# Neighbour aggregation as three split-precision passes from the fifth batch on, in a four-layer graph network

**Profile.** One profiled execution on the slowest core, in us unless ns is written; L12 is line 12 of the kernel. 1 busy time (PEld: TensorE's weight loads), 2 busy tenths in 40 slices (PEclk: granted clock), 3 DMA queues, 4 the chain that ended last, 5 costly groups with the idle time before them and its releaser, 6 DMA issues.

```text
span 803.1 us, 15607 instructions
## 1 busy us (share of the span) xinstructions
PE 777.5 (97%) x4629; PEld 623.2 (78%) x4629; DVE 627.5 (78%) x1859; ACT 461.9 (58%) x909; POOL 418.9 (52%) x505
## 2 busy tenths in 40 slices
PE   9899999999999999999999998989999999999995
PEld 7779889888788788798798787868767767666662
DVE  4768768769768768768768777597899999578995
ACT  2354454454454544444454454257999997488883
POOL 1454445345336335345344344261877776259996
PEclk9999999999999999999999999999999999999998
DMA  8021130230230230230330300063524334334422
GB/s 277 13 78 53 55 105 34 70 104 24 81 104 13 91 104 9 95 104 0 104 98 7 104 26 1 27 231 119 191 92 117 99 97 144 96 103 133 143 79 67
DMA packets 50867, 70.20 MB, mean 87 GB/s; under 512 B 3793, under 2 KB 22033, under 8 KB 50705
## 3 DMA queue, kind: packets, MB, share of 16 engines
q1 hardware_dynamic: 50400, 69.65, 26.5%
q10 hardware_dynamic: 432, 0.15, 0.1%
HBM read 52.98 MB, written 16.81 MB: 87 GB/s over the span
## 4 chain that ended last, share of the span: by engine, by line
PE 86%; POOL 4%; issue 3%; DVE 3%; ACT 1%; DMA 1%; POOLq 0%; SPq 0%; DVEq 0%; ACTq 0%
PE bank L1719 28%; PE bank L1723 11%; PE bank L1724 11%; PE bank L1725 11%; PE wide L1719 6%; PE bank L1990 3%; PE wide L1725 2%; PE wide L1724 2%; PE wide L1723 2%; PE bank L1729 2%; PE bank L2003 2%; PE wide L1729 2%; PE wide L2003 1%; POOL zT L858 1%; PE wide L1836 1%
## 5 line engine op out<-in xcount | busy, mean ns | idle before, releaser
L1723 PE MATMUL bank<-c_hi,conv_hi 128*128 128x256 f32 x416 | 122.9, 296 | 1.2 <-POOL c_lo L738 1.2
L1724 PE MATMUL bank<-c_lo,conv_hi 128*128 128x256 f32 x416 | 117.2, 282 | 0.0
L1725 PE MATMUL bank<-c_hi,conv_lo 128*128 128x256 f32 x416 | 117.1, 281 | 0.0
L744 POOL TENSOR_TENSOR AT_lo<-AT,AT_hi 128x512 fp32r<-128x512 f32 x64 | 82.1, 1306 | 66.7 <-ACT AT_hi L936 66.7
L1723 PEld LDWEIGHTS bank<-c_hi,conv_hi 128*128 128x128 f32 x416 | 78.7, 189 | 8.3 <-issue 7.7
L1724 PEld LDWEIGHTS bank<-c_lo,conv_hi 128*128 128x128 f32 x416 | 78.7, 189 | 0.7
L1725 PEld LDWEIGHTS bank<-c_hi,conv_lo 128*128 128x128 f32 x416 | 78.7, 189 | 0.0
L858 POOL TENSOR_SCALAR zT<-AT,c,d 128x512 f32<-128x512 f32 x62 | 55.2, 895 | 23.3 <-PE bank L1990 12.9
L1371 DVE SCALAR_TENSOR_TENSOR nT<-trT,ghT 128x512 f32<-128x512 f32 x16 | 11.1, 691 | 71.1 <-ACT trT L991 71.1
L727 POOL TENSOR_TENSOR x_lo<-x1T,x_hi 128x512 fp32r<-128x512 f32 x16 | 21.4, 1338 | 79.0 <-ACT x1T L932 79.0
L1719 PE MATMUL bank<-adj,xk 128*128 (+1 forms) x128 | 57.9, 594 | 0.6 <-DMA adj<-adj_t 0.6
(11 more groups left out here) (383 smaller groups left out, 2300.8 us busy)
## 6 DMA issues: line engine op xcount, KB each, us to landing
adj<-adj_t SPq DMA_DIRECT2D x23, 1024.0 KB, 7.0
xk<-x_tok SPq DMA_DIRECT2D x16, 256.0 KB, 2.7
xT<-x_fm SPq DMA_DIRECT2D x16, 256.0 KB, 3.0
x_dram<-c1w SPq DMA_DIRECT2D x16, 256.0 KB, 2.0
wh_dram<-whk SPq DMA_DIRECT2D x16, 256.0 KB, 2.1
ebc<-ei_dram SPq DMA_DIRECT2D x16, 256.0 KB, 3.3
whk<-wh_dram SPq DMA_DIRECT2D x16, 256.0 KB, 2.6
hp_dram<-nT SPq DMA_DIRECT2D x16, 256.0 KB, 2.0
```

What stands on the lines that cost most here:

```text
L744: pool.tensor_tensor(ATp[1][:, c, :], AT[:, c, :], ATp[0][:, c, :].bitcast(F32), ALU.subtract).then_inc(s_al, 1)
L1723: pe.matmul(out_, w[0], x[0], start=start, stop=False)
L1724: pe.matmul(out_, w[0], x[1], start=False, stop=False)
L1725: return pe.matmul(out_, w[1], x[0], start=False, stop=stop)
```

**Timings so far.**

- median of three runs: 806.86 us
- the profiled execution's own time: 804.98 us
- its span: 803.1 us
- TensorE (PE) busy: 777.5 us, 97%
- VectorE (DVE) busy: 627.5 us, 78%
- ScalarE (ACT) busy: 461.9 us, 58%
- GpSimd (POOL) busy: 418.9 us, 52%
- TensorE in the chain that ended last: 86%
- idle of DVE before line 1371, released by ACT's line 991: 71.1 us over 16 batches
- cast of 128x512 on ACT (line 936): 617 ns mean

**Task.**

```python
# x: (16, 512, 128), adj: (16, 512, 512), float32
aggregated = einsum('bnm,bmd->bnd', adj, x)                  # layer 0
h = relu(((1.0 + eps) * x + aggregated) @ W1 + b1) @ W2 + b2
x = layernorm(x + h)
# layer 1: two convolutions over the tokens (1 tap, 17 taps), message passing, GRU
xc = relu(bn(conv17(relu(bn(conv1(x.T))))) + x.T).T
A = exp(-dist(x @ w_se.T + b_se)) * adj
xin = concat([xc, A @ relu(x @ w_msg.T + b_msg)])
x = layernorm(x + gru(xin @ w_ih.T + b_ih, x @ w_hh.T + b_hh, x))
# layer 2: graph attention with batch norms; layer 3: attention by exp(e_i + f_j) * adj
```

**Patch.** From batch 4 on, the aggregation is `mm3` on split operands instead of four fp32 matmuls. ScalarE casts the high part of the adjacency of batch t+2 (four casts) before the convolution's relu and the high part of the tokens behind the cast of the new-message input. DVE makes the two low parts (128x2048 and 128x512) behind the low part of the new-message input, line 1366. The adjacency is loaded one batch earlier. The temporaries need two slots more, so the ring has 6 slots instead of 8, and six adjacencies instead of four are loaded again behind the late semaphore for the last layers. Iterations 0 to 2 and 13 to 15 are unrolled.

```diff
-                msgp = [... "msg_hi", "msg_lo" [P, C, D], F32R ...]
+            msgp = pair("msg", [P, C, D])
+            xkp = pair("xk", [P, C, D])
+                adjp = [... "adj_hi", "adj_lo" [P, C, N], F32R ...]
-        WSLOTS = 8
+        WSLOTS = 10
+        PLAIN = 4
...
+        def splits_ahead(t):
+            return not (isinstance(t, int) and not PLAIN <= t + 2 < B)
...
 sync engine, one iteration
-                if not first:
-                    if not last:
-                        sp.wait_ge(s_adj, 16 * t)
-                        load_adj(t + 1)
+                if isinstance(t, int) and 1 <= t < PLAIN - 1:
+                    sp.wait_ge(s_adj, 16 * t)
+                    load_adj(t + 1)
+                if splits_ahead(t):
+                    sp.wait_ge(s_adj, 16 * (t + 1))
+                    load_adj(t + 2)
...
 ScalarE
+            def adj_high(b):
+                act.wait_ge(s_agg, b)
+                act.wait_ge(s_adj, 16 * b)
+                for c in range(C):
+                    act.copy(adjp[0][:, c, :], adj[:, adj_slot(b), c, :]).then_inc(s_adh, 1)
+            def xk_high(b):
+                act.wait_ge(s_x, 16 * (b + 1))
+                act.copy(xkp[0][:], xk[:]).then_inc(s_xkh, 1)
...
                     x2_t(t - 1)
+                if splits_ahead(t):
+                    adj_high(t + 2)
                 act.wait_ge(s_cvx, 2 * (t + 1))
...
                 act.copy(xnp_[0][:], bank[2][:]).then_inc(s_xn, 1)
+                if splits_ahead(t):
+                    xk_high(t + 2)
                 if not last:
                     x1_t(t + 1, 1 - p, not first)
...
 DVE
                 dve.tensor_tensor(xnp_[1][:], bank[2][:], xnp_[0][:].bitcast(F32), ALU.subtract).then_inc(s_xnl, 1)
+                if splits_ahead(t):
+                    dve.wait_ge(s_adh, C * (t + 3 - PLAIN))
+                    dve.tensor_tensor(adjp[1][:], adj[:, adj_slot(t + 2)], adjp[0][:].bitcast(F32),
+                                      ALU.subtract).then_inc(s_adl, 1)
+                    dve.wait_ge(s_xkh, t + 2 - PLAIN + 1)
+                    dve.tensor_tensor(xkp[1][:], xk[:], xkp[0][:].bitcast(F32), ALU.subtract).then_inc(s_xkl, 1)
...
 TensorE, aggregate(b)
+                if not (isinstance(b, int) and b < PLAIN):
+                    pe.wait_ge(s_xkl, b - PLAIN + 1)
+                    pe.wait_ge(s_adl, b - PLAIN + 1)
+                    for c in range(C):
+                        ins = mm3(bank[4][:], [x[:, c, :] for x in xkp], [a[:, c, :] for a in adjp], c == 0, c == C - 1)
+                    ins.then_inc(s_agg, 1)
+                    return
```

More of the change, by code:

```diff
@@ L153, in build @@
             ATp = pair("AT", [P, C, N])
+            msgp = pair("msg", [P, C, D])
+            xkp = pair("xk", [P, C, D])
             with ExitStack() as last_tmp:
-                msgp = [last_tmp.enter_context(nc.sbuf_tensor(f"msg_{n}", [P, C, D], F32R)) for n in ("hi", "lo")]
+                adjp = [last_tmp.enter_context(nc.sbuf_tensor(f"adj_{n}", [P, C, N], F32R)) for n in ("hi", "lo")]
             values = tmp.enter_context(nc.sbuf_tensor("values", [P, B * C * 4 * 5 + P], F32R))
-        WSLOTS = 8
+        WSLOTS = 10
         EARLY = 4
+        PLAIN = 4
         RING = B - WSLOTS
@@ L301, in build @@
         s_mh = sem("s_mh")
+        s_adh = sem("s_adh")
+        s_adl = sem("s_adl")
+        s_xkh = sem("s_xkh")
+        s_xkl = sem("s_xkl")
         s_adj2 = sem("s_adj2")
@@ L381, in iterations @@
         def iterations(eng, iteration):
[L383 to L387, removed]
+            for t in range(PLAIN - 1):
+                iteration(t, t % 2, t == 0, False)
+            with eng.Fori(0, (B - PLAIN - 2) // 2) as i:
+                iteration(i * 2 + PLAIN - 1, 1, False, False)
+                iteration(i * 2 + PLAIN, 0, False, False)
+            for t in range(B - 3, B):
+                iteration(t, t % 2, False, t == B - 1)
+        def splits_ahead(t):
+            return not (isinstance(t, int) and not PLAIN <= t + 2 < B)
         s_ET = sem("s_ET")
@@ L551, in raw @@
             first = at < 12 * D
-            slot = B - 3 if first else B - 2
+            slot = WSLOTS if first else B - 2
             at = at if first else at - 12 * D
```

**Forecast.** The loop over the batches was taken to set the time, with DVE's chain ending the stretch that holds the aggregation. The sum was 806.86 - 0 + about 0.5: 807.3 us, range 804.5 to 810.8.

**Outcome.** New time over old: 1.0102, so slower.

The changed kernel took 813.37 us (median of 6 runs, 811.71 to 814.50) against 805.39 us before (6 runs, 802.94 to 808.46). The ratio is 1.0102 with a 95% interval of 1.0085 to 1.0119: the change costs about 8 us. The profiled execution has a span of 812.1 us against 803.1, so 9.0 us are to be found in the trace.

The account below looks back on a forecast made before the run.

Parts of the forecast that it names:

- the shorter aggregation gives nothing: Loop over the batches: the split takes some 0.6 us from TensorE in each of 12 batches, 7 us, counted as 0.
- DVE's idle gap, in which it waits for the reset gate, holds the two added subtractions: DVE's gap of 4.49 us: subtractions of at most 3.45 us about fill it, delay 0 to 0.2 us per batch.
- two more reloads delay the third layer by little or nothing: Behind the loop: two more adjacencies loaded there delay the third layer by little or nothing; no size given.
- The way to the slower side that I named: Loop: subtractions meet GpSimd, token cast waits for its load; F chain 0.4 us later per batch, 811.7 us; slower 0.25.

**Why the prediction was right about the loop and wrong about the time.**

The forecast was 807.3 us, at most 810.8; the changed kernel took 813.37 us against 805.39 before. The main cause of the slowdown is not in the aggregation. The change's temporaries (the high and low parts) cost two slots of the adjacency's ring, so six adjacencies of 1 MB instead of four are loaded again behind the loop, and the attention row of the third batch of the third layer stands behind them in the same queue. ScalarE waited 6.90 us for it, against 0.40 us before. The kernel before with nothing but two further reloads took 1.008 times its time (1.0055 to 1.0105); the changed kernel with two of the six loaded later, in the gaps of the third layer, took 1.0002 times it (0.9986 to 1.0018). The traces put the cost in the third layer: from ScalarE's first attention row to the end of the program, one execution each, it is 247.5 us in the kernel before, 255.6 in the changed kernel, 254.5 in the kernel before with the two further reloads, and 248.0 in the changed kernel with the two loaded later.

- **That the shorter aggregation gives nothing: right.** I had read that the transposes of the distance features F start 0.06 us behind the end of DVE's chain to F, and that this chain doesn't wait for the aggregation. The aggregation went from about 3.43 to 2.78 us, and the batch kept its 30.60 us. With half of the old aggregation left out, 1.7 us of TensorE per batch, it kept 30.61 us too, and TensorE stood longer for the convolution's input and for F. Up to that first attention row, three executions with the split aggregation took 553.7 to 556.5 us and three with the old one, whole or halved, 555.1 to 556.4.
- **That DVE's idle gap, in which it waits for the reset gate, holds the two added subtractions: right, and a little too careful.** I had 3.45 us at most plus about 1 us beside GpSimd, in a gap of 4.49 us, and a delay of 0 to 0.2 us per batch. They took 2.28 and 1.78 us, the second stretched by 1.1 us beside GpSimd's subtraction, and 0.60 us of the gap was left. The delay is zero.
- **That two more reloads delay the third layer by little or nothing: wrong, and this is the step that failed.** The forecast's sum has no term for it and its text gives no reason; it is worth about 8 us. What was left out is what stands behind these loads in the queue. The trace of the kernel before had it: the attention row of the third batch was issued at 560.00, was used at 571.09, and ScalarE had already waited 0.40 us for it. So its slack was gone, and the four adjacencies in front of it set its landing. Two more at the pace of that burst (four, 4.2 MB, from about 558 to 570 us) are 6 us more, an estimate; ScalarE's wait grew by 6.50 us. To these come about 1.7 us because TensorE, idle for 4.20 us behind that wait, went on at half its clock (0.50): sixteen transposes on which the next batch waited took 2.82 us, against 1.91 us before. This share is read from the trace; no run took the fall of the clock away by itself. The other 0.90 us of the 9.0 in the profiled execution arose before the third layer, most of it at a fall of the clock in the loop's last batch, which executions with the old aggregation show too.
- **The way to the slower side that I named was another one**: both subtractions late in DVE's gap, 0.4 us in each batch, 811.7 us in all. Nothing of it shows. That this number lies near the measured one, and that a slower kernel had a chance of 0.25, is no merit of the prediction.

The Trainium skill, in DMA: Bandwidth & Descriptors, section Queues, rings and completion order, says that each DMA engine consumes the descriptors of one ring in their order. By that rule a small load issued behind a burst waits for the burst's share on each engine. The trace agrees: the row of 256 KB took 12.99 us to land behind six adjacencies, and 3.4 us in the median of the sixteen such rows.

The order in the queue alone is a large part of it: with the attention row of the third batch put ahead of the six adjacencies, and nothing else touched, the changed kernel took 808.21 us, the ratio fell from 1.0102 to 1.0035 (1.0015 to 1.0055), and ScalarE then waited 3.40 us for the next row, which had come behind them.

**What to carry to other kernels.**

A change that takes memory is paid where the memory is given back: follow every constant that moves with it (here how many tiles are loaded again) to the queue that carries the traffic, and look at what stands next in that queue and whether its reader already waits. A saving on an engine that is 97% busy is worth nothing if the stretch ends with a wait for another chain; the start of the next operation 0.06 us behind that chain's end is the sign. Load in the order of need, and put bulk loads with a late deadline into gaps. A long wait can cost more than its own length: here TensorE ran on at half its clock behind it, 1.7 us on top of 6.5.

**What the runs showed of the hardware that was not expected.**

TensorE's granted clock fell to 0.50, the level of 1.2 GHz, behind ScalarE's long wait for the attention row. These are the windows of the changed kernel (us, busy time and instructions of TensorE, its weight loads, DVE, ScalarE and GpSimd, then the clock, the DMA's share and its rate):

```profile
580.00:582.00 2.00, 0.00 (x0) 0.00 (x0) 0.00 (x0) 2.00 (x3) 1.83 (x2) 1.00 0.89 218
582.00:584.00 2.00, 0.47 (x1) 0.18 (x1) 1.85 (x2) 2.00 (x6) 1.94 (x2) 0.84 0.06 22
584.00:586.00 2.00, 1.43 (x4) 0.85 (x5) 0.67 (x2) 2.00 (x8) 1.95 (x3) 0.50 0.00 0
586.00:588.00 2.00, 2.00 (x11) 2.00 (x11) 1.97 (x4) 2.00 (x4) 1.19 (x2) 0.50 0.00 0
588.00:590.00 2.00, 2.00 (x11) 2.00 (x10) 1.21 (x2) 2.00 (x4) 0.72 (x1) 0.50 0.48 183
```

The kernel before with two more reloads has the same fall at the same place behind its wait of 5.63 us. It is missing where the wait was shorter: in the kernel before (0.40 us), with the row put ahead (3.40 us for the next row), and with the two loads moved.

In the profiled execution of the changed kernel the clock fell three times more: at the start of the last batch, which has no aggregation to fill the time, and near 533 and 567 us, where it fell in the kernel before too. The last batch:

```profile
486.00:488.00 2.00, 0.70 (x5) 0.49 (x5) 1.90 (x9) 1.16 (x3) 2.00 (x4) 0.95 0.00 0
488.00:490.00 2.00, 2.00 (x9) 2.00 (x10) 1.97 (x7) 0.00 (x0) 1.25 (x2) 0.50 0.00 0
490.00:492.00 2.00, 2.00 (x15) 2.00 (x14) 0.65 (x3) 0.43 (x1) 0.00 (x0) 0.70 0.00 0
```

From 488 to 490 us it was at 0.50, right behind a stretch in which TensorE was busy 0.70 of 2.00 us, and the last batch took 31.48 us from its predecessor's transposes of F to its own instead of 30.6. The kernel before was busy 0.66 us in the same stretch and kept a clock of 1.00. With half of the aggregation left out the last batch took 31.65 us; with only the attention row's load moved it took 30.53 us, with the split aggregation in place. So some executions lose about 0.9 us there and some don't; what decides it was not found. The split aggregation isn't needed for it: in the kernel before with two more reloads, whose loop is unchanged, the clock fell to 0.50 there as well (490 to 492 us), and the last batch took 30.87 us. In the changed kernel this loss is most of the 0.90 us by which the profiled execution entered the third layer late.
